# Causal masks of a fused transformer kernel's first attention: from matmuls on TensorE to a VectorE pass and GpSimd zeroing

**Profiler page.** The page is one execution under the profiler, slowest core; times in us unless marked ns, Lnnn a source line. Parts: engine busy times, 40 slices in busy tenths (PEclk is TensorE's granted clock), DMA queues, the critical chain, the costliest instruction groups (busy, mean ns, idle before and its releaser), DMA issues.

```text
span 1188.5 us, 16234 instructions
## 1 busy us (share of the span) xinstructions
PE 1052.2 (89%) x5747; PEld 746.0 (63%) x5748; DVE 602.0 (51%) x1273; ACT 379.6 (32%) x683; POOL 164.9 (14%) x147
## 2 busy tenths in 40 slices
PE   4988899889888986989899999999999999999990
PEld 3754566456655653757787787877778665566660
DVE  4466555466636553345665564665556344222234
ACT  2235412531352133334433533543353121111110
POOL 4022200020011000002102201300310005000015
PEclk9969999989998999889999999999999999999995
DMA  5950720090009001220000000000030562111104
GB/s 181 166 170 30 80 28 2 1 105 1 1 10 97 1 2 46 97 80 1 1 2 1 18 0 0 0 18 0 0 124 1 189 236 71 31 49 44 44 28 149
DMA packets 44803, 62.44 MB, mean 53 GB/s; under 512 B 7159, under 2 KB 37751, under 8 KB 44375
## 3 DMA queue, kind: packets, MB, share of 16 engines
q1 hardware_dynamic: 42126, 54.73, 20.0%
q0 software_dynamic: 2640, 7.21, 1.9%
HBM read 37.33 MB, written 11.81 MB: 41 GB/s over the span
## 4 chain that ended last, share of the span: by engine, by line
PE 70%; DVE 16%; ACT 7%; issue 4%; POOL 1%; DMA 1%; DVEq 0%; POOLq 0%; ACTq 0%; SPq 0%
PE ps L1230 13%; PE ps L1506 8%; PE ps L1243 7%; PE ps L1666 7%; PE ps L1579 5%; PE ps L1301 3%; PE ps L1683 3%; PE ps L1571 3%; DVE arena L860 3%; PE ps L1320 3%; PE ps L1271 2%; ACT arena L667 2%; DVE xhat L759 2%; PE ps L1344 2%; DVE ssq L972 2%
## 5 line engine op out<-in xcount | busy, mean ns | idle before, releaser
L860 DVE TENSOR_REDUCE arena<-ps 128x1 f32<-128x512 f32 (+3 forms) x256 | 119.9, 489 | 51.8 <-PE ps L1303 45.8
L1506 PE MATMUL ps<-arena_parts,gates_bc_parts 128*128 128x512 f32 x384 | 109.9, 408 | 4.3 <-DVE arena L981 3.7
L557 ACT ACTIVATE arena<-ps 128x1280 f32<-128x1280 f32 x64 | 77.5, 1236 | 97.4 <-PE ps L1346 97.4
L1301 PE MATMUL ps<-arena 99*128 99x512 bf16 (+3 forms) x256 | 82.3, 331 | 15.9 <-DVE arena L860 12.6
L764 DVE SCALAR_TENSOR_TENSOR utmp<-ps,gates_bc 128x256 f32<-128x256 f32 x64 | 27.0, 422 | 133.4 <-PE ps L1579 72.2
L1230 PE MATMUL ps<-arena_parts,gates_bc_parts 128*128 128x512 f32 x256 | 90.0, 442 | 0.8 <-ACT arena_parts L514 0.7
L467 POOL TENSOR_TENSOR rnorm<-ssq,minus_half 128x8 f32<-128x8 f32 x32 | 52.7, 1648 | 241.2 <-DVE ssq L975 241.2
L1506 PEld LDWEIGHTS ps<-arena_parts,gates_bc_parts 128*128 128x128 f32 x384 | 69.5, 189 | 24.5 <-DVE arena L981 9.3
L1666 PE MATMUL ps<-arena,gates_bc 128*128 x184 | 82.9, 593 | 0.5 <-ACT gates_bc L713 0.5
L667 ACT ACTIVATE arena<-ps,nmax 128x192 f32<-128x192 f32 (+1 forms) x128 | 50.3, 404 | 93.7 <-DVE nmax L959 93.7
L1344 PE MATMUL ps<-arena 102*128 102x512 bf16 (+3 forms) x256 | 66.3, 305 | 5.2 <-ACT arena L557 2.9
(11 more groups left out here) (184 smaller groups left out, 1986.2 us busy)
## 6 DMA issues: line engine op xcount, KB each, us to landing
arena<-arena SPq DMA_DIRECT2D x96, 128.0 KB, 6.8
arena<-in_gu SPq DMA_DIRECT2D x8, 1024.0 KB, 13.9
WA<-in_dn SPq DMA_DIRECT2D x8, 512.0 KB, 12.2
routed_rows<-arena SPq DMA_DIRECT2D x23, 128.0 KB, 1.9
gates_bc<-routed_rows SPq DMA_DIRECT2D x23, 128.0 KB, 2.0
routed_out<-gates_bc POOLq DMA_DIRECT2D x23, 128.0 KB, 2.0
x_all<-in_x SPq DMA_DIRECT2D x4, 512.0 KB, 13.3
arena<-in_wkv SPq DMA_DIRECT2D x1, 2048.0 KB
```

What stands on the lines that cost most here:

```text
L557: ac.activation(probs[:, h % 8, :], banks(3 * (h % 2), 3)[:, 0:KM], ACT.Exp, scale=float(D0) ** -0.5).then_inc(s["a_exp"], 1)
L860: v.reduce_max(rowmax[:, h:h + 1, qt], ps[:, banks_of[u % len(banks_of)], 0:(qt + 1) * P], AX_X)\
L1301: mm(ps[:, bank, 0:(qt + 1) * P], qst[0:MAX_ROW, h, qt * P:(qt + 1) * P], kst[0:MAX_ROW, h, 0:(qt + 1) * P], start=True, stop=False)
L1506: last = mm(ps[:, bank + half, :], h[:, c, t * P:(t + 1) * P], w[:, c, col + half * 512:col + half * 512 + 512], start=(i == 0), stop=(i = ...
```

**Timings so far.**

- median of three runs: 1190.06 us (1186.94 to 1191.94)
- span of the profiled execution: 1188.5 us
- TensorE matmul / weight load busy: 1052.2 us (89%) / 746.0 us (63%)
- VectorE busy: 602.0 us (51%)
- ScalarE busy: 379.6 us (32%)
- GpSimd busy: 164.9 us (14%)
- chain that ended last: PE 70%, DVE 16%, ACT 7%, issue 4%

**Reference program.**

```python
scores = einsum('bhqd,bhkd->bhqk', q, k)
scores = where(causal, scores, -1e30) + slopes[:, None, None] * (j - i)
w = softmax(scores / sqrt(16), axis=-1)
ctx = einsum('bhqk,bhkd->bqhd', w, v)
x = x + ga * (ctx @ Wo + bo)          # then layernorm, SwiGLU feed-forward of 1024
...                                   # layer 2: windowed attention, routed experts
```

**Patch.** The mask matmuls of both score forms go. In the unit form, VectorE's `reduce_max` becomes one `tensor_tensor_reduce`, which adds a mask row block (zeros, then the diagonal mask) to the scores, writes the sum back to PSUM and gives the row maximum; a semaphore increment stands ahead of each. In the transposed form, the exponentials are taken of unmasked scores, and GpSimd then writes zeros over the masked half of the four diagonal blocks of each head by two `affine_select` instructions (three blocks, then one); the products with V wait for GpSimd instead of ScalarE. A mask tile of 512 columns replaces two of 128, and one small load less is issued. `H0` is 16, `HG` 8, `P` 128, `S` 512.

```diff
@@ -91,8 +91,7 @@
         modT = sb("modT", [P, 2, 12, B])
         ident = sb("ident", [P, P])
         identb = sb("identb", [P, P], BF16)
-        maskq = sb("maskq", [P, P], BF16)
-        maskk = sb("maskk", [P, P], BF16)
+        maskq = sb("maskq", [P, S], BF16)
         maskw = sb("maskw", [P, WIN + P], BF16)
         before = sb("before", [P, P], BF16)
         ones_b = sb("ones_b", [P, P], BF16)
...
@@ -124,7 +123,8 @@
         parts = ar(o, 3072).bitcast(BF16).rearrange("p (i a n) -> p i a n", i=4, a=3); o += 3072
         resid = ar(o, 2048).rearrange("p (i n) -> p i n", i=4); o += 2048
         vaug = ar(o, 2048).rearrange("p (t h c) -> p t h c", t=NT, h=H0); o += 2048
-        probs = ar(o, 8 * KM).rearrange("p (h n) -> p h n", h=8); o += 8 * KM
+        probs = ar(o, 8 * KM).rearrange("p (h n) -> p h n", h=8)
+        diag3 = [ar(o + KM * h, 3 * S) for h in range(8)]; o += 8 * KM
         ctx0 = ar(o, 1024).rearrange("p (t e) -> p t e", t=NT); o += 1024
         ctxT = ar(o, 1024).rearrange("p (c n) -> p c n", c=KE); o += 1024
         oTs = ar(o, 1024).rearrange("p (i n) -> p i n", i=2); o += 1024
...
@@ -408,6 +408,8 @@
             gp.memset(zero_rows, 0.0).then_inc(s["pre_pool"], 1)
             gp.memset(ones_b[:, :], 1.0).then_inc(s["pre_pool"], 1)
             pool.wait_ge(s["pre_pool"], 3)
+            gp.memset(maskq[:, 0:S - P], 0.0).then_inc(s["pre_pool"], 1)
+            pool.wait_ge(s["pre_pool"], 4)
             ln_pool(0)
 
             pool.wait_ge(s["ln_rstd"], 1)
...
@@ -437,6 +439,17 @@
                 gp.tensor_tensor(mparts[0:32, g, 2, :], mres[0:32, g, :], mparts[0:32, g, 1, :], ALU.subtract)\
                     .then_inc(s["a_m4"], 1)
 
+            def drop_future(b, h0, h1):
+
+                for h in range(h0, h1):
+                    pool.wait_ge(s["a_exp"], H0 * b + h + 1)
+                    pool.sem_inc(s["settled"], 1)
+                    three = diag3[h % 8].rearrange("p (k n) -> p k n", n=S)[:, :, 0:P]
+                    gp.affine_select(three, three, [[0, 3], [1, P]], ALU.is_ge, 0.0, base=0, channel_multiplier=-1)
+                    one = probs[:, h % 8, KM_OFF[3]:KM_OFF[3] + P]
+                    gp.affine_select(one, one, [[1, P]], ALU.is_ge, 0.0, base=0, channel_multiplier=-1)\
+                        .then_inc(s["a_zero"], 1)
+
             third_parts(0)
             third_max_part(0, 0)
             pool.wait_ge(s["gabo_done"], 1)
...
@@ -446,12 +459,16 @@
                 pool.wait_ge(s["w_high"], i + 1)
                 gp.tensor_tensor(low, raw, high, ALU.subtract).then_inc(s["w_low"], 1)
             with pool.Fori(0, B - 1) as b:
+                drop_future(b, 0, HG)
                 third_max_part(b, 1)
                 ln_pool(2 * b + 1)
+                drop_future(b, HG, H0)
                 third_parts(b + 1, 2 * b + 2)
                 residual_bias(b + 1, NT * (2 * b + 2))
                 third_max_part(b + 1, 0)
+            drop_future(B - 1, 0, HG)
             third_max_part(B - 1, 1)
+            drop_future(B - 1, HG, H0)
             ln_pool(2 * B - 1)
             ln_pool(2 * B)
             pool.wait_ge(s["b_x"], 1 + TILES)
...
@@ -857,8 +874,10 @@
                 for u in range(u0, u1):
                     h, qt = HG * g + u // 4, QT_ORDER[u % 4]
                     dve.wait_ge(s["a_s1"], 64 * b + 32 * g + u + 1)
-                    v.reduce_max(rowmax[:, h:h + 1, qt], ps[:, banks_of[u % len(banks_of)], 0:(qt + 1) * P], AX_X)\
-                        .then_inc(s["a_max"], 1)
+                    dve.sem_inc(s["settled"], 1)
+                    sc = ps[:, banks_of[u % len(banks_of)], 0:(qt + 1) * P]
+                    v.tensor_tensor_reduce(sc, sc, maskq[:, S - (qt + 1) * P:S], 1.0, -3e38, ALU.add, ALU.max,
+                                           rowmax[:, h, qt:qt + 1]).then_inc(s["a_max"], 1)
 
             def max_resid(b, g):
                 dve.wait_ge(s["a_m1"], 2 * b + g + 1)
...
@@ -899,6 +918,8 @@
             for i in range(2):
                 v_out(0, i)
             dve.wait_ge(s["in_wo0"], 32)
+            dve.wait_ge(s["in_const"], 16 * 5)
+            dve.wait_ge(s["pre_pool"], 4)
             for u in range(8):
                 gate_rows(u)
                 if u == 0:
...
@@ -1299,9 +1320,7 @@
                     if u >= n:
                         pe.wait_ge(s["a_max"], 64 * b + 32 * g + u - n + 1)
                     mm(ps[:, bank, 0:(qt + 1) * P], qst[0:MAX_ROW, h, qt * P:(qt + 1) * P],
-                       kst[0:MAX_ROW, h, 0:(qt + 1) * P], start=True, stop=False)
-                    mm(ps[:, bank, qt * P:(qt + 1) * P], identb[:, :], maskq[:, :], start=False, stop=True)\
-                        .then_inc(s["a_s1"], 1)
+                       kst[0:MAX_ROW, h, 0:(qt + 1) * P], start=True, stop=True).then_inc(s["a_s1"], 1)
 
             def turn_max(b, g):
                 pe.wait_ge(s["a_max"], 64 * b + 32 * g + 32)
...
@@ -1311,7 +1330,7 @@
             def a_core(b, more):
                 def pv(n):
 
-                    pe.wait_ge(s["a_exp"], H0 * b + 4 * n + 4)
+                    pe.wait_ge(s["a_zero"], H0 * b + 4 * n + 4)
                     if n >= 1:
                         pe.wait_ge(s["a_oT"], 4 * b + n)
                     for kt in range(NT):
...
@@ -1341,9 +1360,8 @@
                     sc = banks(3 * (h % 2), 3)
                     for i, kt in enumerate((0, 1, 3, 2)):
                         at = KM_OFF[kt]
-                        mm(sc[:, at:at + KM_W[kt]], kst[0:STACK, h, kt * P:(kt + 1) * P], qst[0:STACK, h, kt * P:S],
-                           start=True, stop=False)
-                        last = mm(sc[:, at:at + P], identb[:, :], maskk[:, :], start=False, stop=True)
+                        last = mm(sc[:, at:at + KM_W[kt]], kst[0:STACK, h, kt * P:(kt + 1) * P],
+                                  qst[0:STACK, h, kt * P:S], start=True, stop=True)
                         if i == NT - 1:
                             last.then_inc(s["a_s2"], 1)
                         if between is not None:
...
@@ -1427,7 +1445,7 @@
                     pe.wait_ge(s["a_vc"], 2)
                     mod_columns(0, range(6, 10))
                     mod_columns(1, range(4))
-                    pe.wait_ge(s["in_const"], 16 * 6)
+                    pe.wait_ge(s["in_const"], 16 * 5)
                     pe.wait_ge(s["preset"], 3)
                 mod_rows(u)
                 if u in (8, 9):
...
@@ -1438,7 +1456,7 @@
             pe.wait_ge(s["a_r1"], 4)
             pe.wait_ge(s["modT_done"], 6)
             pe.wait_ge(s["in_wo0"], 32)
-            pe.wait_ge(s["pre_pool"], 3)
+            pe.wait_ge(s["pre_pool"], 4)
             with pe.Fori(0, B - 1) as b:
                 a_core(b, True)
                 b_all(b, True)
```

More of the change, by code:

```diff
@@ L269, in program @@
         guard_v size_ready gabo_done pre_pool preset ln_stats ln_mv ln_var ln_rstd xhat_ready a_xT a_h a_qk a_p1
-        a_r1 a_p2 a_p3 a_stack0 a_stack1 a_v a_vc a_s1 a_max a_mT a_m1 a_m2 a_m3 a_m4 a_mrow0 a_mrow1 a_s2 a_exp
+        a_r1 a_p2 a_p3 a_stack0 a_stack1 a_v a_vc a_s1 a_max a_mT a_m1 a_m2 a_m3 a_m4 a_mrow0 a_mrow1 a_s2 a_exp a_zero
         a_pv a_oT a_oTT a_rc a_ctx a_cT a_cTe a_o a_tmp a_x a_xb b_xT b_h b_g b_u b_sg b_gt b_o b_tmp b_x c_xT
@@ L299, in _ @@
             sp.dma_start(kst[BIAS_ROW:STACK], kaug_d).then_inc(s["in_const"], 16)
-            for dst, src in ((identb[:, :], identb_d), (maskq[:, :], maskq_d), (maskk[:, :], maskk_d),
+            for dst, src in ((identb[:, :], identb_d), (maskq[:, S - P:], maskq_d),
                              (maskw[:, :], maskw_d), (before[:, :], before_d)):
```

**Outcome.** Change in run time: +2.1%.

The changed kernel takes 1214.41 us (median of four runs, 1212.11 to 1216.92) against 1189.72 us before (four runs, 1186.94 to 1191.94): a ratio of 1.021 with a 95% interval of 1.018 to 1.025, so it is slower. The profiled execution has a span of 1214.0 us.

The account below looks back on a forecast made before the run. Limits: TensorE and VectorE waiting on each other in heads 0 to 7, TensorE in the feed-forward part, ScalarE's exponentials in heads 8 to 15. Savings of 10 and 3 us, losses of 9 and 7: +3 us, 1193 us, between 1179 and 1216.

Parts of the forecast that it names:

- A small loss: Whole kernel: terms sum to +3 us, 1193 us predicted; slower by over 0.5% had chance 0.42.
- a slow zeroing on GpSimd: Heads 8 to 15: zeroing far above 1.2 us would bound them and give over 1210 us.
- In heads 0 to 7 the shorter chain saves some 3 us.: Heads 0 to 7 of a batch's core: without mask matmuls the shorter chain saves some 3 us more.
- 60 ns on each pass.: VectorE's 256 passes: 60 ns each over the 691 ns widest reduction, 160 where it limits or shares: 9 us lost.
- 10 us saved: Mask matmuls removed where TensorE limits, feed-forward parts and about five heads per batch, about 60 ns each: 10 us saved.
- its larger term: Feed-forward parts: masks of 96 units removed where TensorE is the limit, 6 us saved.
- The 4 us foreseen for heads 8 to 15: About five heads of each batch's core, where TensorE is the limit: removed masks save 4 us.
- 7 us lost: GpSimd's zeroing, costed like its 1,176 ns subtraction, ahead of the last product and nearly meeting the third: about 1.7 us per batch.
- The sum.: Whole kernel: 10 us and some 3 us saved, 9 us and 7 us lost, given as +3 us.

**Why the prediction was right in direction and wrong in size.**

The forecast was 1193 us, a few us slower; the kernel takes 1214.4 against 1189.7 us. A small loss, as VectorE's pass outweighs the savings, was foreseen, but the likeliest case was 21 us too low. That the range up to 1216 us held the time was luck: the forecast came to over 1210 us only by a slow zeroing on GpSimd, which did not come (0.82 us per head by its records), and the clock, which made about half of the loss, stood nowhere in it.

The main cause: adding the mask in VectorE's pass makes the stage that prepares heads 0 to 7 of each batch, where TensorE and VectorE hand two banks to and fro, slower by 23.8 us in four batches (69.6 to 93.4 us), since the pass is longer and since TensorE, which now has less to do and waits more, is granted half its clock for most of it (0.56 to 0.58 of full speed in batches 1 to 3, before 1.00; 0.50 in batch 0, before 0.86). With the maxima's half of the change alone the kernel took 1215.9 us, with GpSimd's zeroing alone 1192.8 us.

- **"In heads 0 to 7 the shorter chain saves some 3 us."** This is the step that failed: it assumed full clock, and put a gain of 3 us where the stage lost 23.8 us. Even with the 7.7 us that the forecast had for VectorE's longer pass here (128 of the 160 passes), that leaves some 19 us. Before, a head took 2.07 us at full clock. With all masks simply left out, a head took 1.92 us in the one batch where the clock held, and 2.47 us in the others once it had fallen; that kernel needed 1189.2 us, just as before. In the changed kernel a head took 2.2 us while the clock still held (the first of batch 3) and 2.74 us with it halved. When the changed kernel got 256 matmuls of zeros in this stage alone, a head took 2.35 us once the clock was full, and the kernel 1201.6 us: 12.8 us less, net of the added work, which is half of the loss of 24.7 us. The clock's whole cost is probably larger, since it was still 0.84 to 0.92 in this stage. The low clock also reached into heads 8 to 15, which took 104.1 us in the changed kernel, 93.0 before and 95.0 with those zeros, though nothing was added there. With matmuls of zeros in the places of all 512 masks the kernel took 1214.6 us, no less than the changed one: the stage and the heads behind it gained 10.0 us, but the feed-forward parts lost 12.7 us again. The Trainium skill, "TensorE: Matmul & The Clock Gate", section "A second HAM failure mode: psum-queue depth-cycling", describes a TensorE that idles briefly between groups of matmuls while cycling through PSUM banks, and so loses its clock again and again; this trace agrees in that the clock falls in each of the four stages in which TensorE waits on VectorE over two banks, and comes back between them.
- **"60 ns on each pass."** This added cost of VectorE's pass was about right. With zeros in the places of all 512 masks, so with TensorE's work as before, a head took 2.35 us at full clock against 2.07: the pass costs 0.28 us per head, 70 ns a unit, 9.0 us for the 32 heads. The separate semaphore step, added alone to the kernel before, cost 0.11 us per head (2.18 against 2.07), the rest is the fused instruction and its accumulator read: the widest pass takes 702 ns against the reduction's 691, but a 141 ns read follows each. The Trainium skill, "VectorE: DVE Perf Modes", section "Two Vector instructions with no wait between them", says that an op that writes out its accumulator is two instructions; the trace agrees with its 256 reads.
- **Not seen at all:** in batches 1 and 2 VectorE stood still for 2.8 us ahead of the first fused pass, where its loop branches back, which lengthened that first head to between 4.55 and 4.97 us, where 2.22 to 2.35 us were due, with TensorE waiting. All four kernels with the fused pass show it; the four with the plain reduction, the one before and three variants of it, do not. It is about 5 us for the two batches.
- **"10 us saved" on TensorE.** The mechanism held and the size of its larger term was off: the feed-forward parts gave 13.7 us, not 6. Four units' worth of that part (512 to 128 columns, with the matmuls between them) fell from 3.88 to 3.45 us, so a removed mask was worth 107 ns there, not 60, or 10.3 us for 96. The other 3.4 us go with the clock: each part has a stretch at half clock around its first matmuls, of 10.2 us before and 6.8 us after. With all masks left out and nothing in their place, this stretch stayed at 10.2 us and the parts gave 11.1 us. The 4 us foreseen for heads 8 to 15 are there where the clock holds: without masks and without zeroing, that stretch took 22.62 against 23.59 us in the one batch at full clock, 1.0 us per batch. In the changed kernel the zeroing and the low clock ate it up.
- **"7 us lost" to GpSimd's zeroing.** Somewhat too much. The two instructions take 524 and 296 ns, together 0.82 us, against the 1,176 ns that was assumed; the last product waited 0.97 us for them. With the zeroing alone, the stretch with heads 8 to 15 took 23.83 us in batch 1, against 22.62 us with neither masks nor zeroing: 1.2 us per batch, 4.8 us in all.
- **The sum.** Two of its terms were rounded down: five heads in four batches at 60 ns a mask are 4.8 us and not 4, and 160 passes at 60 ns 9.6 us and not 9. The two nearly cancel.

The accounts of the changed kernel against the one before, by the traces: +23.8 us in the stage of heads 0 to 7, +11.1 in the stretch behind it (heads 8 to 15), -13.7 in the feed-forward parts, +4.0 up to the end of batch 0's first maxima (where 32 fused passes, 51 ns dearer each, are 1.6 us; the rest was not taken apart, and this part took 72.8 to 75.9 us in the four kernels without the fused pass), others +0.4.

What stays open: whether the pause at the loop's start comes with the loop's length or with the fused passes in it (the loop with them has 377 records on VectorE's queue, the one with the added semaphore steps alone, which has no pause, only 313), what decides in which batch the clock falls when all masks are left out, and which of the small differences makes the kernel with the zeroing alone 0.4% slower.

**What to carry to other kernels.**

Before work is taken from TensorE in a stage where it trades buffers with a slower engine, ask what is left for it to do: cheap matmuls there were hidden behind VectorE, and without them the clock fell to half. Remove work where TensorE is the limit and never waits (here 107 ns per small matmul in the feed-forward part), and try leaving it, or even adding some, where it waits. Here 256 matmuls of zeros gave 12.8 us in the stage that waits, and all of that was lost again when the feed-forward part got its 96 and heads 8 to 15 theirs too. An instruction that yields a reduction beside its result is to be priced with its accumulator read and with the semaphore step that it needs, as a period of the loop and not as its own duration.

**What the runs showed of the hardware that was not expected.**

- A stage of the same instructions took 15.92 us at a granted clock of 1.00 and 19.41 us at 0.59, in two batches of one execution, with VectorE's work the same (14.27 and 14.87 us busy). Which way a stage goes was not decided by its code alone.
- Matmuls that add only zeros made a kernel faster: 1214.4 to 1201.6 us.
- A fused VectorE pass that reads and writes PSUM and gives a maximum costs 702 ns for 512 columns, plus a read of 141 ns that overlaps it in part: with four banks and no waiting, one followed the other every 449 ns on average over the four widths, a plain reduction every 398 ns.
- VectorE stood still for 2.8 us after a taken branch, in both batches that start with one, with a packet of instruction loading inside the pause, and the profile's count of such packets doubled (13 to 26). The Trainium skill, "Runtime: NRT & Kernel Launch", section "Instruction fetch mechanics", says that a taken branch to code that is no longer at hand forces a load before execution goes on; place and count here agree, and no run here varied the loop's length with the fused pass in it.
